# Local attention: the rotation's second product on GpSimd, and q transposed compact and spread over its padded operand by copies

## The diff under test

The second product of the rotation (c2, with the halves of each head swapped) is computed on GpSimd, before its addition. q is written compactly, 512 columns beside the 512 of k, and its transpose goes to a new tile `qt`. VectorE then copies the upper and lower 64 rows of `qt` into the blocks of the padded operand `qf`, whose zeros are set once a layer.

```diff
-        self.qpb = a.put("qpb", [128, 1536], BF16)
+        self.qpb = a.put("qpb", [128, 1024], BF16)
+        self.qt = a.put("qt", [128, 2, 512], BF16)
...
     def sp_qkT(self, e, cl, t):
-        e.dma_start_transpose(out=self.kf[:, :, t * 128:(t + 1) * 128], in_=self.qpb[:, 1024:1536]).then_inc(s["a_kd"], 16)
+        e.dma_start_transpose(out=self.kf[:, :, t * 128:(t + 1) * 128], in_=self.qpb[:, 512:1024]).then_inc(s["a_kd"], 16)
         if g >= 2:
-            e.wait_ge(s["a_S"], FH * (g - 1))
-        e.dma_start_transpose(out=self.qf[:, t % 2, :].rearrange("p (c u) -> p c u", u=128),
-                              in_=self.qpb[:, 0:1024]).then_inc(s[f"a_qd{t % 2}"], 16)
+            e.wait_ge(s["a_qp"], g - 1)
+        e.dma_start_transpose(out=self.qt[:, t % 2, :].rearrange("p (c u) -> p c u", u=128),
+                              in_=self.qpb[:, 0:512]).then_inc(s[f"a_qd{t % 2}"], 16)
...
     def pool_attn
-        e.memset(self.qpb[:], 0.0).then_inc(s["a_qz"], 1)
+        e.memset(self.qf[:], 0.0).then_inc(s["a_qz"], 1)
...
+                if h == 2 and t + 2 < NT:
+                    self.pool_c2(e, cl, t + 2)
                 if h == 4 and t + 2 < NT:
                     self.pool_add(e, cl, t + 2)
...
+    def pool_c2(self, e, cl, t):
+        s, g = self.sems, cl * NT + t
+        if t == 0:
+            e.wait_ge(s["mkt"], cl + 1)
+        if g:
+            e.wait_ge(s["a_add"], g)
+        e.wait_ge(s["a_kc"], g + 1)
+        e.wait_ge(s["a_qc"], g + 1)
+        tab = self.cq[:, 1, :, t * 64:(t + 1) * 64].rearrange("p k (w u) -> p k w u", u=32).unsqueeze(2).broadcast_to([128, 2, FH, 2, 32])
+        src = self.qkc[:].rearrange("p (k h w u) -> p k h w u", k=2, w=2, u=32)[:, :, :, ::-1, :]
+        e.tensor_tensor(self.c2[:].rearrange("p (k h w u) -> p k h w u", k=2, w=2, u=32), src, tab,
+                        ALU.mult).then_inc(s["a_c2"], 1)
...
     def pe_s
             e.wait_ge(s["a_kd"], 16 * (g + 1))
-            e.wait_ge(s[f"a_qd{t % 2}"], 16 * (g // 2 + 1))
+            e.wait_ge(s["a_qp"], g + 1)
...
     def dve_attn
-                if h == 3 and t + 2 < NT:
-                    self.dve_rot(e, cl, t + 2, 1)
+                if h == 5 and 0 <= t + 1 < NT:
+                    self.dve_qpad(e, cl, t + 1)
...
+    def dve_qpad(self, e, cl, t):
+        s, g = self.sems, cl * NT + t
+        if t == 0:
+            e.wait_ge(s["a_qz"], cl + 1)
+        if g >= 2:
+            e.wait_ge(s["a_S"], FH * (g - 1))
+        e.wait_ge(s[f"a_qd{t % 2}"], 16 * (g // 2 + 1))
+        for i in range(2):
+            r = slice(64 * i, 64 * i + 64)
+            x = e.tensor_copy(self.qf[r, t % 2, :].rearrange("p (c i u) -> p c i u", i=2, u=128)[:, :, i, :],
+                              self.qt[r, t % 2, :].rearrange("p (c u) -> p c u", u=128))
+        x.then_inc(s["a_qp"], 1)
```

More of the change, by code:

```diff
@@ L153 @@
 xio0 xio1 xio2 lnsq lnred lnvar lnln lnrs lnout spill yout
-wqkv wo qsr cst0 cst1 cst2 cst3 mkt a_xc a_cast a_xd0 a_xd1 a_q a_k a_v a_kc a_qc a_sq a_ssq a_ln a_rn a_rot a_add a_mul a_qd0 a_qd1 a_kd a_vc
-a_S a_mx a_ex a_pd0 a_pd1 a_pd2 a_pd3 a_av a_qz a_rc a_nrm a_od a_wo res
+wqkv wo qsr cst0 cst1 cst2 cst3 mkt a_xc a_cast a_xd0 a_xd1 a_q a_k a_v a_kc a_qc a_sq a_ssq a_ln a_rn a_rot a_c2 a_add a_mul a_qd0 a_qd1 a_kd a_vc
+a_S a_mx a_ex a_pd0 a_pd1 a_pd2 a_pd3 a_av a_qz a_qp a_rc a_nrm a_od a_wo res
 m_st m_sh0 m_sh1 m_sh2 m_sh3 m_var m_ln m_rs nrmA nrmB nT ln2d ln2a bnd w1_0 w1_1 w1_2 w1_3 w2 mm1 gelu h2 mm2 m_res b2in b2hi b2lo b2out
@@ L532, in pool_add @@
             e.wait_ge(s["a_mul"], 2 * g)
+        e.wait_ge(s["a_c2"], g + 1)
         e.wait_ge(s["a_rot"], g + 1)
@@ L539, in pool_mul @@
         if k:
-            if g % NT == 0:
-                e.wait_ge(s["a_qz"], g // NT + 1)
             if g:
@@ L546, in pool_mul @@
             e.wait_ge(s["a_rn"], g + 1)
[L547 to L555, removed]
+        e.tensor_tensor(self.qpb[:, k * 512:(k + 1) * 512].rearrange("p (h u) -> p h u", u=64),
+                        self.qs[:, k * 512:(k + 1) * 512].rearrange("p (h u) -> p h u", u=64),
+                        self.rn[:, g % 2, 2, k * 8:k * 8 + 8].unsqueeze(2).broadcast_to([128, 8, 64]),
+                        ALU.mult).then_inc(s["a_mul"], 1)
     def pool_mlp(self, e, cl):
@@ L1105, in dve_rot @@
         s, g = self.sems, cl * NT + t
[L1106 to L1118, removed]
+        e.wait_ge(s["a_kc"], g + 1)
+        if g:
+            e.wait_ge(s["a_add"], g)
+        e.wait_ge(s["a_qc"], g + 1)
+        e.tensor_tensor(self.c1[:].rearrange("p (k h u) -> p k h u", k=2, u=64), self.qkc[:].rearrange("p (k h u) -> p k h u", k=2, u=64),
+                        self.cq[:, 0, :, t * 64:(t + 1) * 64].unsqueeze(2).broadcast_to([128, 2, FH, 64]), ALU.mult).then_inc(s["a_rot"], 1)
+    def dve_qpad(self, e, cl, t):
[10 more added lines that the diff above has]
+        x.then_inc(s["a_qp"], 1)
     def dve_ssq(self, e, g):
@@ L1419, in act_qkc @@
             e.wait_ge(s["a_rot"], g)
+            e.wait_ge(s["a_c2"], g)
             e.wait_ge(s["a_sq"], g)
```

## The computation

```python
def rotary_xpos(q, k):
    ...
    q = q * cos * scale + rotate_half(q) * sin * scale
    k = k * cos / scale + rotate_half(k) * sin / scale
    return (q, k)

def _layer(x, wqkv, qs, ksc, wo, lg, lb, w1, b1, w2, b2):
    h = shift_token(x)
    q, k, v = jnp.split(h @ wqkv, 3, axis=-1)      # 8 heads of 64
    q = l2norm(q) * qs
    k = l2norm(k) * ksc
    q, k = rotary_xpos(q, k)
    o = local_attention(q, k, v)
    x = x + o @ wo
    ...
    return x + (a * gelu(g)) @ w2 + b2

x = x + 0.5 * ffn(layernorm(x))     # ffn: _layer twice
x = x + linear_attn(layernorm(x))
x = x + 0.5 * ffn(layernorm(x))
```

## Baseline

| what | value |
|---|---|
| time, median of 3 executions | 4170.92 us (3967.3 to 4344.12) |
| profiled execution, its own time | 3966.72 us |
| its span, slowest core | 3965.2 us (all cores 3950.5 to 3965.2) |
| granted TensorE clock, mean by core | 0.897 to 0.901 |
| busy PE / DVE / ACT / POOL | 78% / 42% / 27% / 26% of the span |
| queue of the transposes (q1) | 518,700 packets, 170.29 MB, 22.8% of 16 engines' span |

### Profiler output for the unedited kernel

One profiled execution on the slowest core, in us unless ns is written; L12 is line 12 of the kernel. 1 busy time (PEld: TensorE's weight loads), 2 busy tenths in 40 slices (PEclk: granted clock), 3 DMA queues, 4 the chain that ended last, 5 costly groups with the idle time before them and its releaser, 6 DMA issues.

```text
span 3965.2 us, 53483 instructions; the slowest of 8 cores (3950.5 to 3965.2 us)
## 1 busy us (share of the span) xinstructions
PE 3109.6 (78%) x17632; PEld 1477.9 (37%) x17632; DVE 1646.1 (42%) x2887; ACT 1075.0 (27%) x1706; POOL 1014.3 (26%) x1035
## 2 busy tenths in 40 slices
PE   0884889998849899847899228749899887599994
PEld 0442334444424344324444014424444344244441
DVE  6785312217843122233555268733221387332212
ACT  2562211206622112023333036511111265121110
POOL 2432331214423312022110124323212243232210
PEclk9996999999959999967999659879999998699997
DMA  7786872736959736142000518919357289293634
GB/s 143 115 143 77 87 85 22 71 59 114 156 63 96 75 32 61 48 88 38 1 1 1 138 23 147 152 20 125 41 54 88 41 147 148 28 118 34 59 34 170
DMA packets 913236, 311.34 MB, mean 79 GB/s; under 512 B 879126, under 2 KB 879382, under 8 KB 912972
## 3 DMA queue, kind: packets, MB, share of 16 engines
q0 software_dynamic: 394272, 137.63, 33.3%
q1 hardware_dynamic: 518700, 170.29, 22.8%
HBM read 304.68 MB, written 16.79 MB: 81 GB/s over the span
## 4 chain that ended last, share of the span: by engine, by line
PE 61%; DMA 10%; DVE 8%; SPq 7%; issue 5%; ACT 4%; POOL 3%; DVEq 0%; ACTq 0%; POOLq 0%
PE PS L832 30%; PE PS L821 16%; DMA a_at<-a_ex 4%; PE PS L723 3%; SPq L386 3%; PE PS L975 2%; POOL m_nrm L599 2%; PE PS L1001 2%; DMA n_xio<-x 2%; ACT a_ex L1455 1%; SPq L402 1%; DVE a_mx L1134 1%; SPq L399 1%; PE PS L989 1%; DMA a_ofm<-a_otm 1%
## 5 line engine op out<-in xcount | busy, mean ns | idle before, releaser
L832 PE MATMUL PS<-m_ln,m_w1b 128*128 128x512 bf16 x5504 | 1214.2, 383 | 14.8 <-DVE m_ln L1252 7.8
L832 PEld LDWEIGHTS PS<-m_ln,m_w1b 128*128 128x128 bf16 x5504 | 541.3, 99 | 682.1 <-issue 45.3
L821 PE MATMUL PS<-m_w2b,m_h 128*128 128x512 bf16 (+1 forms) x2816 | 631.7, 383 | 40.2 <-DMA m_w2b<-b2hl 40.2
L1186 DVE SCALAR_TENSOR_TENSOR m_h<-PS,c_b1a,m_gbf 128x512 bf16<-128x512 f32 (+1 forms) x352 | 264.1, 750 | 885.3 <-ACT m_gbf L1478 885.3
L723 PE MATMUL PS<-a_wqkv,a_xs 128*128 128x512 bf16 x1536 | 408.1, 395 | 258.9 <-DMA a_xs<-a_cast 253.6
L586 POOL DMA_DIRECT2D m_w1b<-fw x352 | 310.8, 892 | 964.1 <-PE PS L832 939.4
L1478 ACT ACTIVATE m_gbf<-PS,c_b1g 128x512 bf16<-128x512 f32 (+1 forms) x352 | 241.8, 687 | 968.5 <-PE PS L832 968.4
L1134 DVE TENSOR_REDUCE a_mx<-PS 128x1 f32<-128x640 f32 (+4 forms) x512 | 377.2, 737 | 182.0 <-PE PS L748 178.9
L1455 ACT ACTIVATE a_ex<-PS,a_mx 128x640 bf16<-128x640 f32 (+4 forms) x512 | 371.2, 728 | 274.1 <-DVE a_mx L1134 267.1
L821 PEld LDWEIGHTS PS<-m_w2b,m_h 128*128 128x128 bf16 (+1 forms) x2816 | 267.9, 98 | 396.1 <-issue 98.6
L1198 DVE TENSOR_TENSOR c_X<-PS,c_X 128x512 f32<-128x512 f32 x128 | 82.5, 686 | 567.4 <-PE PS L821 567.4
(11 more groups left out here) (145 smaller groups left out, 2903.7 us busy)
## 6 DMA issues: line engine op xcount, KB each, us to landing
m_w1b<-fw POOLq DMA_DIRECT2D x336, 256.0 KB, 6.0
m_w2b<-fw POOLq DMA_DIRECT2D x84, 256.0 KB, 7.5
n_xio<-x SPq DMA_DIRECT2D x32, 512.0 KB, 4.7
a_wqkv<-fw_qkv POOLq DMA_DIRECT2D x32, 384.0 KB, 18.3
x2spill<-c_X SPq DMA_DIRECT2D x16, 512.0 KB, 29.4
n_xio<-x2spill SPq DMA_DIRECT2D x16, 512.0 KB, 4.9
y<-c_X SPq DMA_DIRECT2D x16, 512.0 KB, 10.2
l_wst<-aw_qkv POOLq DMA_DIRECT2D x24, 256.0 KB, 4.5
```

Of the source, the lines that this page charges most:

```text
L821: i = e.matmul(reg, self.h2[0:kj, j, tt * 128:(tt + 1) * 128], self.w2b[0:kj, j, oh * 512:(oh + 1) * 512], start=(j == 0), stop=(j == NH - 1))
L832: i = e.matmul(reg, w[:, fc, :], self.ln2[:, fc, off:off + 512], start=(fc == 0), stop=(fc == NF - 1))
L1186: e.scalar_tensor_tensor(self.h2[0:wj, j, th * 512:(th + 1) * 512], self.pa[r % 3][0:wj, :], self.b1a_pp[0:wj, l * NH + j:l * NH + j + 1], ...
```

## On the chip

Change in run time: +0.7%.

The changed kernel is a little slower: the ratio to the kernel before is 1.007, 95% interval 1.0041 to 1.010, about 28 us. The changed kernel took 3994.66 and 4001.51 us (the second is the profiled one), the kernel before beside it 3967.3 to 3972.29 us. Executions with a die at a lower clock (up to 4344 us here) are left out of every time in this document, and lengths of stages are given for cores 4 to 7, whose die was at a mean granted clock of 0.896 to 0.899 in every profile.

The account below looks back on a forecast made before the run. It took attention's transposes (DMA 98% busy) as the bound, VectorE and TensorE close behind. From 0.5 to 0.8 us a tile, less deductions, about 0.55 x 64 = 35 us off 3966.7 gave 3932 us, range 3890 to 3985 us.

Parts of the forecast that it names:

- VectorE loses 1.22 us and gains 0.6 us of copies, 0.6 us net: Attention tile, VectorE: second product (1.22 us) leaves, two half-height bf16 copies at 0.3 us each come; 0.6 us net.
- can start with the first one, so the rotated q is no later: Attention tile, GpSimd: the added pass, sized like its 2.35 us addition, fits as GpSimd idled 7.67 us ahead of that.
- GpSimd's share of busy time (21 of 50 us): Steady part of attention: GpSimd, busy 21.08 of 50 us, has room for the new product.
- The other side: Attention tiles: late copies or GpSimd slowing VectorE's accesses lose about 1.3 us each, ending near 4050 us; over 2% slower: 0.07.
- The price, 83 us: The slower case's loss over the whole attention stage: 1.3 us a tile x 64 tiles = 83 us.
- The other half of it: Attention, VectorE in order: copies wait for a transpose sharing the busy queue; if late, about 1.3 us a tile; chance 0.07.
- put the transposes first: Steady attention: transposes bound a tile at 13.09 us, DMA engines 98% busy; VectorE and TensorE close behind, about 11.8 us.
- 0.55 us a tile: Attention: net gain expected per tile, from 0.5 to 0.8 us less deductions for TensorE and first tiles; times 64, 35 us.
- the DMA term: Attention tile's transposes: 512 of 8192 columns go, saving 0.80 us at best; landings of q and k say 0.5 us.
- a tile of 13.09 us: Steady attention: one tile's time, taken as the distance between two issues of the transpose of q.

## Afterwards

### Why the prediction was wrong

**The outcome and its cause.** The prediction gave 3932 us, a gain of 35 us; the kernel lost 0.7%, about 28 us. The main cause is that VectorE's remaining product waits, inside the instruction, for GpSimd's new product: 2.28 us on average where it needs 1.22 us, 68 us over the 64 tiles, and 89 us with what the copies wait. With GpSimd's cast of x put ahead of its product the loss stayed (3993.62 and 3999.11 us). With that product then replaced by fills of zeros of nearly the same length, which read no SBUF, the product on VectorE took 1.24 us, the four attention stages became 39 us shorter, and the kernel took 3955.18 to 3960.98 us, 0.996 of the time before.

**The step that failed** was the term "VectorE loses 1.22 us and gains 0.6 us of copies, 0.6 us net" a tile. The copies were sized rightly (0.29 us each). The relief was not: the lost product came back as 1.06 us of waiting in the other one and 0.33 us in the copies, so VectorE's busy time rose by 47 us in place of falling by 38 us. Moving the product alone, with q still transposed whole, showed it bare: 63 us of waiting for 78 us of work saved, and a ratio of 1.0012. The trace before could have told: where its products on VectorE stood beside a pass of GpSimd they took 1.83 and 2.06 us in place of 1.22 us.

**The sentence that sounded like safety was the collision.** The prediction argued that the new product "can start with the first one, so the rotated q is no later". They do start close together (0.94 us apart in the timeline of the changed kernel), as both wait for the same copy of q. GpSimd's share of busy time (21 of 50 us) said that it had room; it said nothing on whom it would keep waiting.

**The other side** was named: GpSimd's longer occupation slowing VectorE, at a loss of about 1.3 us a tile. The mechanism was right. The 1.3 us came with no working, so that the waiting measured 1.4 us a tile is luck, and it was meant as the loss, which was 0.4 us a tile. The price, 83 us, was too high: 28 us showed. In the same change VectorE lost a product and the transposes a part of their work; how the rest of the waiting was taken up was not measured. But it stood only as a rival with a chance of 0.07, and no part of it went into the sum. The other half of it, copies waiting for a late transpose, came only in the first tiles: VectorE idled 20.0 us in 6 places for it, over the whole kernel.

**The transposes.** The prediction put the transposes first, as the DMA engines were 98% busy. That held: before, they made up most of the chain of work that ended last, and q's transpose now landed in 2.4 us in place of 3.3 us. But 0.55 us a tile was too much to expect from it. With the copies and the small transpose alone, product on VectorE, the time was that of before (3975.16 and 3977.26 us), and VectorE, with its maxima and the copies, had taken the transposes' place on that chain. Even with nearly all waiting gone (15 us left) the gain was 0.4%, about 16 us, not 35. The prediction had seen VectorE at 45.32 of 50 us busy and still took the DMA term nearly whole. It also took a tile of 13.09 us for all 64, where most stages had 13.6 to 13.9 us in their steady part. Which wait keeps the other 19 us was not tried.

### What to carry to other kernels

Work moved from VectorE to GpSimd isn't gone from VectorE when both read SBUF at the same time: look for VectorE's instructions with two SBUF operands, or bf16 copies, in the stretch where the new GpSimd pass will run, and count one pass as waiting for the other. A wait that sits inside an instruction is in no list of waits and makes an engine look busier; compare the minimum and the median duration of the same line. When an experiment takes a wait away and nothing is won, first see whether it went elsewhere: holding GpSimd's product back until VectorE's was done took 68 us of waiting out of the product and put 62 us into the copies, and the kernel stayed at 4003.1 us.

### What the runs showed of the hardware

- VectorE's float32 product of two SBUF operands took 1.21 us alone, and up to 3.17 us beside GpSimd's product of 2.12 us. It waited for GpSimd's cast as well (1.97 us, on record at 1006.74 us in the changed kernel), for its multiplication by the norm (1.83 and 2.06 us in the kernel before), and the cast for it (1.03 us alone, 2.04 us behind the product). The exclusion goes both ways and the tiles need not be the same.
- Beside GpSimd's fills of zeros the same product took 1.22 us. The pass of 2.13 us was exchanged there for two fills of together 2.05 us. The Trainium skill, SBUF — State Buffer, section "SBUF: two separate sides", puts this condition on the lock (two SBUF inputs, against a GpSimd operation that reads SBUF), and the runs agree with it: 1.22 us against 2.65 us.
- A pair of 64x512 bf16 copies took 0.58 us alone and 2.18 us beside GpSimd's addition. Maxima from PSUM (0.81 us), the sum over one SBUF operand (1.21 us) and residual additions with one operand in PSUM (0.68 us) kept their durations through all of it.
- The Trainium skill, Perfetto Trace Analysis, section "Identifying the Most-Contended Engine", takes the occupancy of VectorE as a fair measure of how near it is to its limit. Here that measure and the traces differ: 89 of the 1693.2 us were waiting. The same page's section "Optimizing Scalar/DVE Operations" warns that moving work between these two engines might not help, and the run with the moved product alone agrees, with 1.0012.
